# Opening order, scratch clearing and step schedule of an attention and expert-routing kernel

**Profile.** How to read it: one execution, slowest core, us unless ns; L and a number is a source line. 1 busy time by engine, 2 the same in 40 slices (tenths; PEclk the granted TensorE clock), 3 DMA queues, 4 the chain that set the end, 5 groups by cost and what they waited for, 6 DMA issues and landing times.

```text
span 718.5 us, 12502 instructions
## 1 busy us (share of the span) xinstructions
PE 448.9 (62%) x3877; PEld 243.4 (34%) x3877; DVE 416.4 (58%) x992; ACT 276.5 (38%) x364; POOL 378.0 (53%) x517
## 2 busy tenths in 40 slices
PE   1541776988688877887789875320025999888300
PEld 1220333434334343443334332110012677566300
DVE  1432875585577876778778501467774655531177
ACT  2402045565566565766557563010000332223022
POOL 3225114457637566465854645078007577777444
PEclk9955578797989899999989889555555999999755
DMA  7472774633344435445342000401002222321273
GB/s 138 108 154 52 209 202 96 135 83 83 84 97 105 105 71 116 102 102 132 86 102 50 18 23 17 137 15 8 0 1 47 65 81 81 105 83 50 70 193 117
DMA packets 72372, 63.24 MB, mean 88 GB/s; under 512 B 14776, under 2 KB 63416, under 8 KB 72320
## 3 DMA queue, kind: packets, MB, share of 16 engines
q1 hardware_dynamic: 69248, 56.04, 33.0%
q0 software_dynamic: 3072, 6.49, 3.4%
HBM read 32.25 MB, written 26.06 MB: 81 GB/s over the span
## 4 chain that ended last, share of the span: by engine, by line
PE 29%; DVE 21%; DMA 13%; SPq 12%; issue 12%; POOL 7%; ACT 4%; DVEq 1%; ACTq 0%; POOLq 0%
DVE nmx L1274 5%; PE S L774 5%; PE S L596 5%; DMA turned<-rope 4%; PE S L765 4%; SPq L314 4%; PE S L552 3%; DVE rope L1452 2%; SPq L304 2%; PE S L525 2%; PE S L606 2%; ACT PT L844 2%; DMA brb<-in_br 2%; POOL rope L998 1%; SPq L417 1%
## 5 line engine op out<-in xcount | busy, mean ns | idle before, releaser
L1274 DVE TENSOR_REDUCE nmx<-S 128x2 f32<-128x768 f32 (+3 forms) x176 | 190.9, 1118 | 50.7 <-PE S L532 49.4
L844 ACT ACTIVATE PT<-S 128x1024 f32<-128x1024 f32 x160 | 159.0, 1021 | 92.5 <-PE S L552 92.5
L1016 POOL TENSOR_SCALAR_AFFINE_SELECT PT<-PT 128x256 f32<-128x256 f32 x256 | 95.8, 407 | 115.1 <-ACT PT L844 115.0
L525 PE MATMUL S<-Kt,Qt 48*128 48x128 bf16 (+3 forms) x512 | 74.0, 343 | 36.3 <-DVE nmx L1274 26.2
L596 PE MATMUL S<-PT,V 128*32 128x512 f32 (+3 forms) x1056 | 92.4, 471 | 1.5 <-POOL PT L1016 1.5
L1147 POOL DMA_INDIRECT PT<-h_scr,Qt x48 | 50.4, 1050 | 57.4 <-issue 50.2
L552 PE MATMUL S<-Qt,Kt 50*128 50x384 bf16 (+3 forms) x512 | 66.9, 329 | 20.2 <-DVE nmx L1274 9.7
L1157 POOL DMA_INDIRECT acc_scr<-PT,Qt x48 | 49.2, 1026 | 19.2 <-issue 13.1
L532 PE MATMUL S<-masks 64*128 64x128 bf16 (+2 forms) x704 | 58.2, 247 | 0.2 <-issue 0.2
L998 POOL TENSOR_TENSOR rope<-rope,turned 128x512 f32<-128x512 f32 x14 | 17.5, 1265 | 74.0 <-DMA turned<-rope 74.0
L946 ACT ACTIVATE PT<-S,Qt 128x768 f32<-128x768 f32 x32 | 28.8, 901 | 69.7 <-PE S L765 69.7
(11 more groups left out here) (183 smaller groups left out, 697.0 us busy)
## 6 DMA issues: line engine op xcount, KB each, us to landing
qk_scr<-parts SPq DMA_DIRECT2D x32, 192.0 KB, 2.8
Qt<-qk_scr SPq DMA_DIRECT2D x32, 192.0 KB, 4.3
Kt<-qk_scr SPq DMA_DIRECT2D x32, 192.0 KB, 4.5
turned<-rope SPq DMA_DIRECT2D x32, 128.0 KB, 2.4
qk_scr<-parts SPq DMA_DIRECT2D x32, 128.0 KB, 2.8
acc_scr<-RB SPq DMA_DIRECT2D x8, 512.0 KB, 6.1
V<-in_w SPq DMA_DIRECT2D x16, 256.0 KB, 3.3
RB<-rden_scr SPq DMA_DIRECT2D x72, 32.0 KB
```

Source lines behind the costliest of these rows:

```text
L525: pe.matmul(bank[:, e * w:e * w + w], Qt[rows, par, j, P * qt:P * qt + P], Kt[rows, par, j, 0:w], start=(e == 0), stop=False, skip_group_c ...
L844: act.activation(o, banks, ACT.Exp, scale=SCALE).then_inc(s["score_free"], 1)
L1016: pool.affine_select(out=blocks, in_=blocks, compare_op=ALU.is_ge, fill=0.0, base=0, pattern=[[0, 2], [1, P]], channel_multiplier=-1).then ...
L1274: dve.tensor_reduce(o, S[:, 2 * slot:2 * slot + 2, 0:heads * w].rearrange("p h (e n) -> p h e n", e=heads), axis=AX_X, op=ALU.max, negate= ...
```

**Starting point.**

| | us |
|---|---|
| time, median of 3 (715.11 to 719.51) | 715.64 |
| the profiled execution's own time | 720.24 |
| its span | 718.5 |
| PE busy | 448.9 |
| DVE busy | 416.4 |
| POOL busy | 378.0 |
| ACT busy | 276.5 |

**Task.**

```python
mod = (_silu(c) @ wmod).reshape(8, 6, 1, -1)          # sa, ca, ga, sb, cb, gb; ga and gb kept at |.| >= 0.25
h = layernorm(x) * (1 + ca) + sa                      # x: (8, 512, 128)
q, k, v = h @ Wq.T + bq, h @ Wk.T + bk, h @ Wv.T + bv # 16 heads of 8
q, k = apply_rope(q), apply_rope(k)
att = softmax(causal(einsum('bhqd,bhkd->bhqk', q, k) / sqrt(8)))
x = x + ga * (einsum('bhqk,bhkd->bhqd', att, v) merged @ Wo.T + bo)
h = layernorm(x) * (1 + cb) + sb
# routing of 4096 tokens, 8 experts, top 2; each expert takes its 768 best tokens
out = zeros.at[tok].add(w * (gelu(h[tok] @ w1 + b1) @ w2 + b2))
x = x + gb * (layernorm(out) * ln_g + ln_b)
```

**Modification.**

- Opening: input loads are reordered and split into groups, and the first projection waits for `table_in` (rotary tables, wqk, bias) where it waited for all small weights. The two projections of batches 0 and 1 use two PSUM banks. DVE does the sums and differences of batch 0 (`split_first`), ACT issues half of its swaps, part writes and fills. POOL clears tiles earlier, and batch 2 is normalised and turned before the loop.
- The 11 DMAs that zero the DRAM arrays leave the opening, with the wait for them, and are issued by SP in bodies 6 and 7 from a tile of their own.
- Loop: projections of batch i+2 move from steps 2 and 3 to 0 and 1, their rotary work from 3 and 4 to 1 and 2; batch i+3 is normalised and turned at the end of the body. DVE's maximum searches alternate with its other work, and where a step has as many "e" as "m" jobs, the kind that comes first alternates too. POOL does both rotary sums in step 6, after its masks. The residual stands in step 14, was 15. The maxima are stored with heads outermost.

```diff
 NX = 5 * PAIRS // 2
 NJ = 11 * PAIRS // 4
 FILLED = 2
-PROJ_STEPS = (2, 3)
-ROPE_STEPS = (3, 4)
...
     taken = [0]
     for n in range(H):
         taken.append(taken[-1] + MAX_JOBS[n % len(MAX_JOBS)])
...
         step, e = t // 2, 5 * (t // 4) + (0, 1, 2, 4)[t % 4]
         ex = [("e", e + n, step, t % 2 if step % 2 == 0 else (t % 2) * 2 + n) for n in range((1, 1, 2, 1)[t % 4])]
         mx = [("m", n, *maxima[n]) for n in range(taken[(t - 2) % H], taken[(t - 2) % H + 1])]
-        halves.append([job for two in zip_longest(*((ex, mx) if len(ex) > len(mx) else (mx, ex))) for job in two if job])
+        first_e = len(ex) > len(mx) or (len(ex) == len(mx) and last == "m")
...
             sp.dma_start(sct[:, :], d["cT"]).then_inc(s["first_in"], 16)
-            sp.dma_start(wmod, d["wmod"]).then_inc(s["first_in"], 16)
-            sp.dma_start(cst[:, TABLES:], d["cst"][:, TABLES:]).then_inc(s["first_in"], 16)
+            sp.dma_start(cst[:, TABLES:TABLES + P], d["cst"][:, TABLES:TABLES + P]).then_inc(s["first_in"], 16)
+            sp.dma_start(wmod[:, 0:3 * D], d["wmod"][:, 0:3 * D]).then_inc(s["first_in"], 16)
+            sp.dma_start(wqk[:, :, :], d["wq4"][:, 0:4:2, :]).then_inc(s["table_in"], 16)
+            sp.dma_start(bq4[:, :], d["bq4"]).then_inc(s["table_in"], 16)
+            sp.dma_start(cst[:, 0:TABLES], d["cst"][:, 0:TABLES]).then_inc(s["table_in"], 16)
             sp.dma_start(Xt[:, 2], x_rows[:, 1]).then_inc(s["x1_in"], 16)
-            sp.dma_start(cst[:, 0:TABLES], d["cst"][:, 0:TABLES]).then_inc(s["w_in"], 16)
-            sp.dma_start(wqk[:, :, :], d["wq4"][:, 0:4:2, :]).then_inc(s["w_in"], 16)
-            sp.dma_start(bq4[:, :], d["bq4"]).then_inc(s["w_in"], 16)
+            sp.dma_start(wmod[:, 3 * D:6 * D], d["wmod"][:, 3 * D:6 * D]).then_inc(s["rows_in"], 16)
+            sp.dma_start(cst[:, TABLES + P:], d["cst"][:, TABLES + P:]).then_inc(s["w_in"], 16)
...
                 if a:
                     write_parts(i + 2, par, 0)
                     write_parts(i + 2, par, 1)
+                elif m:
+                    clear_sums(0)
+                else:
+                    clear_sums(1)
+                    clear_rows()
                 if m:
                     max_out(i + 1, 0)
                     max_rows(i + 1, 1 - par, 0)
...
-            swap_halves(0)
+            def clear_sums(k):
+                acc_z = acc_scr.rearrange("(k n p) f -> p k n f", k=2, p=P)
+                for n in range(BASE // P, (BASE + NTOK) // P, 8):
+                    sp.dma_start(acc_z[:, k, n:n + 8, :],
+                                 zero[:, 0:D].unsqueeze(1).to_broadcast([P, 8, D])).then_inc(s["scratch_zero"], 16)
+
+            def clear_rows():
+
+
+                h2_z = h2_scr[BASE + NTOK:, :].rearrange("(n p) f -> p n f", p=P)
+                wait("h2_out", 16 * 7)
+                sp.dma_start(h2_scr[0:BASE, :].rearrange("(n p) f -> p n f", p=P), zero[:, :].unsqueeze(1).to_broadcast([P, QT, ROW]))\
+                    .then_inc(s["scratch_zero"], 16)
+                for n in range(0, SB, 3):
+                    sp.dma_start(h2_z[:, n:n + 3, :], zero[:, :].unsqueeze(1).to_broadcast([P, 3, ROW])).then_inc(s["scratch_zero"], 16)
+
+            swap_halves(0, (0, 1))
             for k in range(2):
-                write_parts(0, 0, k)
+                write_parts(0, 0, k, (0,))
+            swap_halves(1)
             sp.wait_ge(s["rows_cleared"], 1)
-            fill(0, 0, 0, None)
-            fill(0, 0, 1, None)
-            swap_halves(1)
+            fill(0, 0, 0, None, (0,))
+            fill(0, 0, 1, None, (0,))
+            for k in range(2):
...
-
...
-            clear_sums(0)
-            for k in range(2):
-                write_parts(1, 1, k)
+            fill(1, 1, 0, None)
             max_out(0, 0)
             max_rows(0, 0, 0)
-            fill(1, 1, 0, None)
-            clear_sums(1)
-            sp.dma_start(h2_scr[0:BASE, :].rearrange("(n p) f -> p n f", p=P), zero[:, 0:QT * ROW].rearrange("p (n f) -> p n f", n=QT))\
-                .then_inc(s["scratch_zero"], 16)
-            for n in range(0, SB, 3):
-                sp.dma_start(h2_z[:, n:n + 3, :], zero[:, 0:3 * ROW].rearrange("p (n f) -> p n f", n=3))\
-                    .then_inc(s["scratch_zero"], 16)
-            sp.wait_ge(s["scratch_zero"], 16 * NSCRATCH)
...
-            def project(b, par, n):
+            def project(b, par, n, bank=0):
                 if n == 0:
                     pe.wait_ge(s["hT_sb"], b + 1)
-                misc = take_bank(WORK_BANK, "rope_sb", 4 * b + 2 * n + 2)
+                misc = take_bank(bank, "rope_sb", 4 * b + 2 * n + 2)
                 pe.matmul(misc, wqk[:, n, :], hT[:, par, :], start=True, stop=True).then_inc(s["proj_ps"], 1)
...
-            pe.wait_ge(s["w_in"], 16 * NW)
+            pe.wait_ge(s["table_in"], 48)
             for n in range(2):
-                project(0, 0, n)
+                project(0, 0, n, n)
             turn_x(1)
             mod_rows(0)
             for n in range(2):
-                project(1, 1, n)
+                project(1, 1, n, n)
+            mod_rows(1)
+            pe.wait_ge(s["w_in"], 16 * NW)
             project_v(0, 0)
-            mod_rows(1)
             mod_rows(2)
...
+            turn_x(2)
             pe.wait_ge(s["job_free"], len(FIRST_MAXIMA))
...
+            pe.wait_ge(*held[PV_BANK])
...
-                held[WORK_BANK], held[PV_BANK] = (s["x2_sb"], i + 1), (s["Y_sb"], STACKS * i + 2)
+                held[WORK_BANK] = (s["hT_sb"], i + 3) if a or m else (s["x2_sb"], i + 1)
+                held[PV_BANK] = (s["Y_sb"], STACKS * i + 2)
                 for t in range(H):
                     ring(i, par, t, m)
-                    if a and t == 1:
-                        turn_x(i + 2)
+                    if a and t in PROJ_STEPS:
+                        project(i + 2, par, PROJ_STEPS.index(t))
+                    if t == 3:
+                        turn_max(i, 1)
                     if t in (2, 3):
                         values(i - 1, 1 - par, 3, t == 2)
-                    if a and t in PROJ_STEPS:
-                        project(i + 2, par, PROJ_STEPS.index(t))
-                    if t == 4:
-                        turn_max(i, 1)
                     if t == 5:
                         turn_h2(i)
-                    for g, step in enumerate(VALUE_STEPS):
-                        if t in (step, step + 1):
-                            values(i, par, g, t == step)
                     if m and t == 8:
                         project_v(i + 1, 1 - par)
                     if t == 9:
                         turn_max(i + 1, 0)
                     if t == 12:
                         project_out(i, 1 - par)
-                    if t == 14:
+                    if t == 13:
                         turn_att(i)
+                    if a and t == 15:
+                        turn_x(i + 3)
+                    for g, step in enumerate(VALUE_STEPS):
+                        if t in (step, step + 1):
+                            values(i, par, g, t == step)
...
+            def write_parts(b, par, t, hh):
+                act.wait_ge(s["parts_sb"], 2 * b + t + 1)
+                act.nop(nofuse=True)
+                rows = slice(64 * hh, 64 * hh + 64)
+                for part, first, n in ((0, 0, 3), (1, 3, 2), (2, 5, 1)):
+                    src = parts[rows, 0, part:part + 1, :].to_broadcast([64, n, T]) if t == 0 else parts[rows, 1, 0:n, :]
+                    act.dma_start(qk_scr[par, t, hh, first:first + n].rearrange("s r t -> r s t"), src).then_inc(s["parts_out"], 16)
+
+            def fill_first(hf, hh):
+                js = slice(4 * hf, 4 * hf + 4)
+                rows = slice(64 * hh, 64 * hh + TROWS)
+                for t, tile in enumerate((Qt, Kt)):
+                    src = qk_scr[0, t, hh].rearrange("s (f j) t -> (s f) j t", j=PAIRS)[:, js]
+                    act.dma_start(tile[rows, 0, js, :], src).then_inc(s[f"fill{hf}"], 16)
+
...
-            norm_first(0, 1)
+            norm_first(0, 1, range(QT))
             act.wait_ge(s["mod_steps"], 2)
             turn_x(0, 0)
-            norm_first(1, 2)
-            act.activation(V[:, :, :, :].rearrange("p a n c -> p (a n c)"), cst[:, TABLES:TABLES + 1].to_broadcast([P, 4 * QT * H * 16]),
-                           ACT.Copy, scale=0.0).then_inc(s["V_zero"], 1)
-            for k in range(2):
-                part1(0, k)
+            norm_first(1, 2, range(QT))
             turn_x(1, 1)
-            for k in range(2):
-                part2(0, k)
+            swap_halves(0, (2, 3))
             mod_rows(0)
-
             for step in (part1, part2):
                 for k in range(2):
-                    step(1, k)
+                    step(0, k)
+            for k in range(2):
+                write_parts(0, 0, k, 1)
             mod_rows(1)
+            act.wait_ge(s["parts_out"], 192)
+            act.wait_ge(s["rows_cleared"], 1)
```

(229 more changed lines are left out.)

68 lines of the change are left out of this document (26 added, 42 removed).

**Effect.** Faster: a run takes 2.8% less time than it did.

The changed kernel takes 695.75 us (median of 4 runs, 694.56 to 702.24), the kernel before 717.41 us beside it; the ratio is 0.972 with a 95% interval of 0.965 to 0.979. The forecast was 677 us with a range of 660 to 692: right in direction, too large by about 19 us. The profiled execution took 696.05 us with a span of 694.3.

What follows compares the result with a forecast made beforehand. The prediction took the opening's chain of small steps and the six loop bodies preparing a later batch as the places that matter: 715.6 - 29 (opening) - 10 (loop) = 677 us, range 660 to 692.

Steps and rivals of the forecast that it cites:

- The opening's sum: Opening: savings of 8, about 4, about 4 and 13 us together start the loop 29 us earlier, near 68.
- Projecting as soon as the rotary tables are there: Opening: batch 0's projections start near 12 instead of 20.0, no longer behind the last small weight; 8 us.
- two PSUM banks and VectorE for batch 0's sums: Opening, projections to first part write (17.0 us): two banks and one engine save about 4 us.
- The writes on two queues: Opening: the 12 part writes take 7.85 us of issuing; two queues save about 4 us.
- The stretch from the last write issued to the first maximum search: Opening: 28.5 us become 15 with batch 1's swap first and fills on two queues; 13 us less.
- that earlier projections hide ACT's wait for the rotary sum: Loop: projections two steps earlier hide 1.7 of ACT's 2.3 us wait a body; 10 us over six bodies.
- zeroing in bodies 6 and 7: Zeroing moved from the opening into bodies 6 and 7, where no parts are written; nothing counted for it.
- The rival named for the other side: Loop: new step order delays score jobs by over 4.5 us in each of eight bodies; about 723 us, slower 0.02.
- the milder form: Loop: the retimed loop gains nothing, giving 687 us; no chance of its own stated.

**Why the direction was right and the size wrong.**

**The measured outcome.** The change takes 21.7 us off by the medians (695.75 us against 717.41, where 677 had been forecast) because the loop starts 27.5 us earlier; the retimed loop gives none of the 10 us that were counted for it and takes 3.2 us longer (343.8 against 340.6 us from first to last score job). The miss of 19 us, by stages of the two profiled executions, is 13.2 of the loop, 1.5 of the opening, 1.8 because the kernel before took 717.4 beside the change and 715.6 in the sum, and 2.5 because the profiled execution of the kernel before was that much further above its median than the changed kernel's.

**The opening's sum held (29 us counted, 27.5 measured) by luck: three of its four terms came out too large and one too small.** Projecting as soon as the rotary tables are there was counted at 8 us. The projections did start 9.0 us earlier (11.05 for 20.02), but the swap behind them (the DMA that exchanges halves of the rows for the rotary sum) was issued by SP only at 21.05, behind six input loads that occupy it from 10.02 to 20.93, and landed at 28.16 where it had landed at 31.6: 3.5 us are left. From that landing to the first part write (at 31.7, was 37.0) two PSUM banks and VectorE for batch 0's sums brought 1.8 us, not 4. The writes on two queues took 5.4 instead of 7.85 us, 2.5 of the 4 counted. The stretch from the last write issued to the first maximum search was the large one: 28.5 us became 9.3, 19.2 saved where 13 were counted. With only the swap of batch 1 put back behind the fills, the kernel took 708.7 us, 13 more, the first search started at 56.9 instead of 46.4 and the loop 10.4 us later. So this order of two issues carries more than a third of the opening's 27.5 us.

**The step that failed: that earlier projections hide ACT's wait for the rotary sum.** The forecast took the wait as 2.3 us a body and counted 1.7 of it as gone in six bodies, 10 us. Its four bodies were those with the short waits; over all six the kernel before waited 18.0 us, 3.0 a body. In the changed loop the projections moved two steps forward, and the rotary work ended on average 9.0 us into a body instead of 12.8. The swap that must follow went out at 13.4 us on average, before the change at 13.5. In SP's program the denominators stand ahead of the swap, and they wait for ACT's copy of the value sums, which the change moved from step 3 to step 4 (it starts 11.3 us into the body, was 10.2). So the engine that computes was made earlier and the queue that carries was not; ACT's wait grew to 21.5 us in six bodies. The Trainium skill, "DMA: Bandwidth & Descriptors", section "Anatomy of one DMA — SWDGE (gpsimd) path", states that a semaphore wait happens on the issuing sequencer before dispatch; the trace agrees: the swap's data were ready at 119.85, its issue came at 124.36.

The runs show that the place of the swap is what keeps the wait. With the swap alone moved ahead of the denominators it goes out 10.1 us into a body on average, and the kernel takes 684.7 us (ratio 0.954, interval 0.949 to 0.960, against 0.972, 0.965 to 0.979), 11 us less than the change; the loop falls from 343.8 to 331.3 us. ACT's wait vanishes in the three bodies in which the swap lands 5.4 us earlier, and these fall by 13.8 us together; in the three in which four fills stand just ahead of the swap it lands no earlier, the wait stays at 3.6 to 4.1 us, and these bodies are 6.6 us longer. Part of the gain is the clock: TensorE is busy for 266 us instead of 281 on the same work. With the maximum rows' trip through DRAM put ahead of the swap, which pushed it back to 15.5 us, ACT waited 34.9 us, TensorE waited for ACT's exponentials for 36.2 us instead of 7.2, and the kernel took 706.8 us, 11 us more than the change.

That the forecast's 10 us would come with SP's order changed too is not shown. With the loop of before in the new opening the kernel took 691.3 us (interval 0.956 to 0.996) and its profiled loop 332.1 us, as long as the retimed loop with the swap first (331.3), with the same wait of ACT in total (11.6 and 11.5 us). In that older loop the swap goes out 13.0 us into a body, no earlier than in the changed one. So moving the swap made good what the retiming had cost; which part of the retiming cost it stays open.

**What the sum left out.** In the kernel before, SP began body 0 only behind the zeroing and its wait, 10.8 us after the first score job; in the new opening, without the zeroing, the loop of before took 40.6 us for body 0 instead of 48.3. In the changed kernel 5.8 us came (42.5), uncounted, and bodies 1 to 7 gave 9.0 back (292.3 us before, 301.3 after), so that the loop ends 3.2 us longer. The zeroing alone does not explain the 5.8: put back into the opening of the changed kernel, it made body 0 2.1 us longer (44.6).

**The new wait came with it but is not the main one.** In each of the eight bodies of the changed kernel TensorE waits 2.1 to 4.2 us, 22.8 us in all (3.0 before), for the maximum rows of the second half, which SP writes out behind the swap. I took this for the main cause, and that theory fell: with the rows written out and read back ahead of the swap the wait was gone (2.0 us), and the kernel was slower (706.8 us); with the swap alone moved ahead 18.9 us of the wait stayed, and the kernel was 11 us faster. With the swap first and the rows early too it took 680.1 us, ratio 0.954 (0.939 to 0.969), which the intervals do not tell from the swap alone. What the rows cost by themselves stays open.

**The loop of before in the new opening** took 691.3 us (ratio 0.976, interval 0.956 to 0.996), no slower than the change can be shown to be. So the whole measured gain comes from the opening and from leaving the zeroing out of it. How much of it is the zeroing stays open: put back, it gave 700.9 us, ratio 0.975 (0.969 to 0.980), not told from the change's 0.972 (0.965 to 0.979); the loop then started 1.3 us later. That I counted nothing for zeroing in bodies 6 and 7 can't be judged closer than that: body 6 took 42.0 us with it and 39.6 without, but 36.3 to 38.2 with it in the three kernels in which SP's order in the body was another.

**The rival named for the other side**, that the new order in the steps costs over 4.5 us more in each of eight bodies, did not come; the milder form, a loop that gains nothing, did, but its time of 687 was too low by the further 3.2 us of the loop, 1.5 of the opening and the 4.3 us of the two kernels' times described above.

**What to carry to other kernels.**

Before a computation is moved earlier, look at what carries its result: here its DMA stood in program order behind others that waited for something later, and it went out no earlier (13.4 us into a body, was 13.5) until the order of issues was moved as well. Issued earlier is not landed earlier either: behind four fills the swap went out 1.9 us earlier and landed no earlier. Price the order of DMA issues like an engine's order, by when each one's data are ready and by who waits for it. In an opening, let the transfer whose result the longest chain needs go ahead of large ones; here one such change of order was worth 13 us of 708.7.

**What was not expected of the hardware.**

A short stall of TensorE was paid for twice. In body 6 of the changed kernel it sat idle for 4.19 us until 358.7; there the granted clock (third column from the end) went from 1.00, the 2.4 GHz level, to 0.51, the 1.2 GHz level, for the next 14 us, in which it was busy almost all the time:

```profile
354.00:358.00 4.00, 0.51 (x12) 0.03 (x4) 0.91 (x1) 0.06 (x1) 1.48 (x4) 1.00 0.07 17
358.00:372.00 14.00, 13.04 (x100) 7.92 (x104) 7.48 (x12) 4.92 (x5) 3.77 (x6) 0.51 0.49 134
372.00:385.00 13.00, 11.76 (x140) 5.32 (x131) 10.52 (x18) 9.05 (x12) 6.96 (x16) 1.00 0.16 45
```

Over the loop the granted clock was 0.87 in the changed kernel, 0.86 with the late swap and 0.92 with the swap first, with TensorE busy for 281, 280 and 266 us on the same work. The Trainium skill, "TensorE: Matmul & The Clock Gate", section "HAM oscillation — how this bites in real kernels", describes such a fall where TensorE waits for a transfer between bursts; the trace agrees, with 14 us at 0.51 behind the stall of 4.19 us. The price varied: with the swap first, a stall of 4.25 us until 218.6 was followed by 3.4 us at 0.50, and the clock was back at 1.00 behind them.

A transfer that is small in itself also landed late behind large ones: with batch 1's swap behind the fills it landed 7.2 us after its last issue (43.02 + 2.64 to 52.8), ahead of them 2.1 us after it (37.16 + 2.58 = 39.74 to 41.8).
